# A vision tower's images transferred and embedded by halves, small scale arithmetic moved to GpSimd, and a new program order

### What is the reference?

```
h = patches(x) @ tok_W + tok_b + positions         # 37 tokens of 192 per image, one a class token
h = h + attention0(layernorm(h))                   # 12 heads of 64, causal softmax
h = h + ffn0(layernorm(h))                         # two quantised layers (below), silu gate between
h = h + attention1(layernorm(h))                   # rotary, erf weights instead of softmax
h = h + attention2(layernorm(h) * g1 + b1)         # softmax
h = h + moe(layernorm(h) * g2 + b2)                # 8 experts of 768, top 2

def bitlinear(x, w, g):
    n = x * rsqrt(mean(x * x) + 1e-6) * g
    s = 127 / max(max(abs(n)), 1e-5)               # one per row
    q = clip(round(n * s), -128, 127) / s
    sw = 1 / max(mean(abs(w)), 1e-5)
    return q @ (clip(round(w * sw), -1, 1) / sw).T
```

### What does the change do?

The image tensor is laid out by halves. The first half comes in two chunks of the contraction, as does the embedding weight, and the second half in one transfer behind the first two pieces of the attention weights. The second half's embedding is a step of TensorE's list, behind the first half's transposes; its normalisation on VectorE and GpSimd is also by steps. The matmuls of ones at the start are 24 of float32r with 148 columns instead of 12 of float32 with 128. In the quantised layers GpSimd, not VectorE, adds the epsilon to the variance (`root_rows`) and makes the output scale (`output_scale`). All four lists are in a new order.

```diff
-EARLY = 12
+EARLY = 24
     "tensor": """
-        qk0.0 turn1.23 scores0.0 val0.01 turn0.0 scores0.1 qk0.1 turn0.1 quant.0 keep_turn0_0.1 val0.23 scores0.2
-        weight0.01 scores0.3 turn0.2 oturn0.0 weight0.2 oproj0.0 turn0.3 oturn0.12 weight0.3 oproj0.1 oturn0.3 rturn.0
+        embed.1 qk0.0 turn1.23 scores0.0 val0.01 turn0.0 scores0.1 qk0.1 quant.0 turn0.1 keep_turn0_0.1 val0.23
+        weight0.01 scores0.2 oturn0.0 scores0.3 oproj0.0 turn0.2 oturn0.1 weight0.2 oproj0.1 oturn0.2 turn0.3 oproj0.2
...
     "vector": """
-        masks.0 qk0_out.0 softmax0.0 val0_out.0 rparts.0 val0_out.1 softmax0.1 qk0_out.1 mean.0 val0_out.2 ternary.0
+        sum1.2 masks.0 sum1.3 qk0_out.0 y1.23 softmax0.0 val0_out.01 softmax0.1 qk0_out.1 mean.0 val0_out.2 ternary.0
...
     "scalar": """
-        qk0_out.0 turn1_out.23 magnitude.0 rready.0 exp0.0 turn0_out.0 exp0.1 qk0_out.1 turn0_out.1 magic.0 high0.0123
+        qk0_out.0 turn1_out.23 exp0.0 turn0_out.0 magnitude.0 exp0.1 qk0_out.1 magic.0 turn0_out.1 rready.0 high0.0
...
     "gpsimd": """
-        bias.01 low0.0123 root1.012 root2.01 root1.3 rstd3.0 root2.2 rstd3.1 root2.3 keys1.0 rstd3.23 low1.0123 keys1.1
+        rstd1.2 bias.0 rstd1.3 low0.0 bias.1 low0.12 root1.0 low0.3 root1.1 dsc1.0 root1.2 dsc1.1 root2.0 dsc2.0 root2.1
...
-            for c in range(3):
-                sp.dma_start(xp[:, 2 * c:2 * c + 2, :], t["x"][:, 2 * c:2 * c + 2, :]).then_inc(IN[f"x{c}"], 16)
+            for c in range(2):
+                sp.dma_start(xp[:, 0, 3 * c:3 * c + 3, :], t["x"][:, 0, 3 * c:3 * c + 3, :]).then_inc(IN[f"x{c}"], 16)
...
                 if c == 1:
+                    sp.dma_start(xp[:, 1, :, :], t["x"][:, 1, :, :]).then_inc(IN["x2"], 16)
                     sp.dma_start(mask_in[:, :], t["masks"]).then_inc(IN["masks"], 16)
...
             def root_rows(i):
-                pool.wait_ge(F["var1"], i + 1)
+                pool.wait_ge(*after(L2, "mv", i))
+                nc.gpsimd.tensor_scalar(rq[0][:, i:i + 1], mv[:, i, 1:2], 1.0 + EPS_RMS, EPS_LN * EPS_RMS, ALU.mult, ALU.add
+                                        ).then_inc(pool_own, own_p.one())
+                pool.wait_ge(pool_own, own_p.n)
                 nc.gpsimd.tensor_tensor(rms[0][:, i:i + 1], rq[0][:, i:i + 1], halfneg[:, :], ALU.pow).then_inc(F["rms1"], 1)
...
+            def output_scale(k, i):
+                pool.wait_ge(F[f"am{k + 1}"], i + 1)
+                if i == 0:
+                    pool.wait_ge(Q["rec"], 2)
+                nc.gpsimd.tensor_tensor(dscale[k][:, i:i + 1], amaxc[k][:, i:i + 1], w127[0:R, k:k + 1], ALU.mult
+                                        ).then_inc(F[f"ds{k + 1}"], 1)
...
             for _ in range(EARLY):
-                nc.tensor.matmul(ps[:, 7, 0:128], ones[:, :], ones[:, :], start=True, stop=True)
-            for c in range(NK // 2):
-                pe.wait_ge(IN[f"x{c}"], 32)
-                for i in range(T):
-                    for k in (2 * c, 2 * c + 1):
-                        mm = nc.tensor.matmul(ps[0:R, 2 * i, 0:D], xp[:, k, cols(i)], wtok[:, k, :],
-                                              start=(k == 0), stop=(k == NK - 1))
-                    if k == NK - 1:
-                        mm.then_inc(TK["done"], 1)
+                nc.tensor.matmul(ps[:, 7, 0:HALF], ones_r[:, 0:128], ones_r[:, :], start=True, stop=True)
+            def embed(half):
+                for c in range(2):
+                    if half == 0:
+                        pe.wait_ge(IN[f"x{c}"], 32)
+                    elif c == 0:
+                        pe.wait_ge(IN["x2"], 16)
+                    for i in range(2):
+                        for k in range(3 * c, 3 * c + 3):
+                            mm = nc.tensor.matmul(ps[0:R, 4 * half + 2 * i, 0:D], xp[:, half, k, cols(i)], wtok[:, k, :],
+                                                  start=(k == 0), stop=(k == NK - 1))
+                        if c == 1:
+                            mm.then_inc(TK["done"], 1)
+
+            embed(0)
...
-                dve.wait_ge(*after(L2, "mv", i))
-                nc.vector.tensor_scalar(rq[0][:, i:i + 1], mv[:, i, 1:2], 1.0 + EPS_RMS, EPS_LN * EPS_RMS, ALU.mult, ALU.add
-                                        ).then_inc(F["var1"], 1)
...
-                nc.vector.tensor_scalar(dscale[k][:, a], amaxc[k][:, a], w127[0:R, k:k + 1], None, ALU.mult
-                                        ).then_inc(F[f"ds{k + 1}"], 1)
```

More of the change, by code:

```diff
@@ L54 @@
     "tensor": """
-        qk0.0 turn1.23 scores0.0 val0.01 turn0.0 scores0.1 qk0.1 turn0.1 quant.0 keep_turn0_0.1 val0.23 scores0.2
-        weight0.01 scores0.3 turn0.2 oturn0.0 weight0.2 oproj0.0 turn0.3 oturn0.12 weight0.3 oproj0.1 oturn0.3 rturn.0
-        oproj0.2 up.0 oproj0.3 rturn.1 keep_oturn0_2.2 up.1 rturn.2 keep_oturn0_3.4 up.2 keep_oturn0_3.94 hturn.0
-        keep_oturn0_3.2 down.0 keep_oturn0_3.4 hturn.1 keep_oturn0_3.2 down.1 rturn.3 keep_up_2.2 up.3 keep_up_2.7
-        turn3.01 proj1.0 hturn.23 keep_up_2.3 down.23 scores1.01 turn3.23 keep_down_2.8 weight1.0 proj1.1 weight1.1
@@ L60 @@
[L60 to L64, removed]
@@ L65 @@
-        logits.3
+        embed.1 qk0.0 turn1.23 scores0.0 val0.01 turn0.0 scores0.1 qk0.1 quant.0 turn0.1 keep_turn0_0.1 val0.23
+        weight0.01 scores0.2 oturn0.0 scores0.3 oproj0.0 turn0.2 oturn0.1 weight0.2 oproj0.1 oturn0.2 turn0.3 oproj0.2
+        rturn.0 weight0.3 rturn.1 up.01 keep_oturn0_2.2 oturn0.3 keep_oturn0_2.4 oproj0.3 keep_oturn0_2.3 rturn.2
+        keep_oproj0_2.6 hturn.0 up.2 down.0 keep_oturn0_3.5 hturn.1 keep_oturn0_3.2 down.1 keep_oturn0_3.1 rturn.3
+        keep_oproj0_3.2 up.3 keep_hturn_0.2 turn3.0 keep_up_2.92 turn3.1 proj1.0 hturn.23 keep_up_2.3 down.23 scores1.0
@@ new lines @@
+        keep_hturn_2.3 turn3.2 scores1.1 turn3.3 keep_down_2.3 weight1.0 proj1.1 oturn1.0 weight1.1 oproj1.0 scores1.2
+        oturn1.1 scores1.3 oproj1.1 keep_oturn1_0.1 weight1.2 keep_oturn1_0.5 weight1.3 keep_oturn1_0.3 oturn1.2 turn5.0
+        keep_oturn1_0.1 turn5.1 oproj1.2 oturn1.3 proj2.0 oproj1.3 keep_oturn1_1.1 scores2.0 turn5.2 scores2.1
+        keep_oturn1_2.6 turn5.3 turn2.0 proj2.1 weight2.0 scores2.2 turn2.1 scores2.3 weight2.1 oturn2.0 turn2.2
+        oturn2.1 keep_weight2_0.3 weight2.2 oproj2.0 turn2.3 oproj2.1 oturn2.2 weight2.3 turn6.0 keep_oturn2_0.3
@@ L66 @@
+        oproj2.2 oturn2.3 keep_oturn2_0.1 turn6.1 oproj2.3 logits.0 keep_oturn2_1.1 resid.01 logits.1 resid.2
+        keep_oturn2_2.1 turn6.2 keep_oturn2_2.5 logits.2 turn6.3 keep_oturn2_3.4 logits.3 resid.3
     """,
     "vector": """
-        masks.0 qk0_out.0 softmax0.0 val0_out.0 rparts.0 val0_out.1 softmax0.1 qk0_out.1 mean.0 val0_out.2 ternary.0
-        val0_out.3 softmax0.2 norm0.01 softmax0.3 norm0.2 res0.0 rows.0 scale1.0 int1.0 norm0.3 res0.1 rows.1 scale1.1
-        res0.2 int1.1 rows.2 scale1.2 gated.0 int1.2 root2.0 gated.1 scale2.0 root2.1 res0.3 int2.0 scale2.1 rows.3
@@ new lines @@
+        val0_out.3 norm0.01 softmax0.23 res0.0 rows.0 norm0.2 scale1.0 res0.1 rparts.0 rows.1 int1.0 scale1.1 int1.1
+        res0.2 rows.2 norm0.3 scale1.2 gated.0 root2.0 gated.1 scale2.0 int1.2 root2.1 int2.0 res0.3 scale2.1 rows.3
+        int2.1 scale1.3 int1.3 res_f.0 gated.2 y3.0 res_f.1 root2.2 y3.1 gated.3 scale2.2 root2.3 scale2.3 int2.23
+        proj1_out.0 res_f.23 y3.23 weigh1.01 norm1.0 proj1_out.1 norm1.1 res1.0 weigh1.2 res1.1 x1.0 weigh1.3 x1.1 y5.0
+        norm1.2 y5.1 norm1.3 res1.2 x1.2 y5.2 res1.3 x1.3 softmax2.0 y5.3 softmax2.12 norm2.01 softmax2.3 norm2.2 res2.0
@@ L75 @@
+        y6.0 res2.1 norm2.3 y6.1 low6.0 res2.2 low6.1 res2.3 y6.23 low6.23
     """,
     "scalar": """
-        qk0_out.0 turn1_out.23 magnitude.0 rready.0 exp0.0 turn0_out.0 exp0.1 qk0_out.1 turn0_out.1 magic.0 high0.0123
-        exp0.2 turn0_out.2 oturn0_out.0 exp0.3 turn0_out.3 oturn0_out.12 round1.0 oturn0_out.3 rturn_out.0 round1.1
-        gate_act.0 rturn_out.1 round1.2 gated.0 gate_act.1 rturn_out.2 gated.1 round2.0 gate_act.2 hturn_out.0 round2.1
-        round1.3 hturn_out.1 rturn_out.3 gated.2 gate_act.3 turn3_out.01 gated.3 round2.23 proj1_out.0 hturn_out.23
@@ new lines @@
+        oturn0_out.0 high0.123 exp0.2 turn0_out.2 exp0.3 oturn0_out.12 round1.0 turn0_out.3 round1.1 rturn_out.01
+        gate_act.0 round1.2 oturn0_out.3 gated.0 gate_act.1 gated.1 round2.0 rturn_out.2 hturn_out.0 round2.1 gate_act.2
+        hturn_out.1 round1.3 rturn_out.3 gated.2 turn3_out.0 gate_act.3 turn3_out.1 round2.2 gated.3 round2.3
+        proj1_out.0 hturn_out.23 erf1.0 high1.012 turn3_out.23 high1.3 erf1.1 oturn1_out.0 proj1_out.1 oturn1_out.1
+        erf1.23 oturn1_out.2 turn5_out.01 oturn1_out.3 proj2_out.0 turn5_out.2 exp2.0 turn5_out.3 turn2_out.0
@@ L85 @@
+        proj2_out.1 exp2.1 turn2_out.1 exp2.2 high2.01 oturn2_out.0 turn2_out.2 oturn2_out.1 exp2.3 high2.2 turn2_out.3
+        dup6.0 high6.0 oturn2_out.2 dup6.1 oturn2_out.3 high6.1 logits_out.0 gelu_set.0 dup6.2 high6.2 dup6.3 high2.3
```

(60 more changed lines are left out.)

### What does the profiler show before the change?

The page is one execution under the profiler, slowest core; times in us unless marked ns, Lnnn a source line. Parts: engine busy times, 40 slices in busy tenths (PEclk is TensorE's granted clock), DMA queues, the critical chain, the costliest instruction groups (busy, mean ns, idle before and its releaser), DMA issues.

```text
span 248.6 us, 4880 instructions; the slowest of 8 cores (240.3 to 248.6 us)
## 1 busy us (share of the span) xinstructions
PE 231.2 (93%) x1868; PEld 208.6 (84%) x1868; DVE 160.5 (65%) x371; ACT 125.2 (50%) x271; POOL 99.1 (40%) x133
## 2 busy tenths in 40 slices
PE   8978939999999989799899999979999999999994
PEld 8767429958988879698889999969999999999993
DVE  0073514169779988836773807695398999996673
ACT  2003082447438443902117655923497788786552
POOL 8353300008313241680521101883068988892000
PEclk9999965999999999999979999996799999999999
DMA  6999889600500000014000000032002464100001
GB/s 141 203 248 298 148 280 262 272 0 4 204 23 0 3 0 4 0 40 185 0 3 0 0 3 3 0 127 99 0 0 73 151 221 157 67 5 0 0 0 39
DMA packets 6703, 20.28 MB, mean 82 GB/s; under 512 B 1335, under 2 KB 3143, under 8 KB 6360
## 3 DMA queue, kind: packets, MB, share of 16 engines
q1 hardware_dynamic: 5864, 18.54, 23.8%
q0 software_dynamic: 384, 0.84, 2.4%
q10 hardware_dynamic: 432, 0.59, 0.9%
HBM read 19.74 MB, written 0.23 MB: 80 GB/s over the span
## 4 chain that ended last, share of the span: by engine, by line
PE 64%; DVE 13%; DMA 7%; SPq 6%; POOL 4%; issue 3%; ACT 2%; DVEq 0%; POOLq 0%; ACTq 0%
PE ps L770 14%; DMA select_in<-in_select_dram 7%; PE ps L495 5%; PE ps L496 5%; PE ps L779 3%; PE ps L638 3%; PE ps L570 3%; PE ps L558 3%; PE ps L780 3%; PE ps L786 3%; PE ps L784 3%; PE ps L785 3%; PE ps L731 2%; PE ps L499 2%; PE ps L500 2%
## 5 line engine op out<-in xcount | busy, mean ns | idle before, releaser
L432 POOL TENSOR_TENSOR e1l<-est,e1h 128x768 fp32r<-128x768 f32 x16 | 30.4, 1914 | 61.1 <-ACT e1h L940 61.1
L1387 DVE TENSOR_TENSOR gl<-graw,gh 128x296 fp32r<-128x296 f32 x48 | 39.3, 819 | 6.6 <-ACT gh L1029 5.8
L770 PE MATMUL ps<-xT,e1h 128*128 128x296 f32 x144 | 36.6, 318 | 0.0
L770 PE MATMUL ps<-xT,e1l 128*128 128x296 f32 x96 | 29.0, 313 | 0.0
L1029 ACT CAST gh<-graw 128x296 fp32r<-128x296 f32 x48 | 21.0, 438 | 13.0 <-PE ps L786 9.0
L770 PEld LDWEIGHTS ps<-xT,e1h 128*128 128x128 f32 x144 | 26.6, 203 | 0.2 <-issue 0.2
L495 PE MATMUL ps<-xf,w 128*128 128x148 f32 x108 | 24.4, 310 | 0.7 <-ACT xf L827 0.7
L1380 DVE TENSOR_TENSOR graw<-graw,ps 128x296 f32<-128x296 f32 x48 | 21.6, 453 | 3.6 <-PE ps L797 3.6
L1023 ACT ACTIVATE graw<-ps 128x296 f32<-128x296 f32 x48 | 19.9, 414 | 7.6 <-PE ps L770 7.6
L496 PE MATMUL ps<-xf,w 128*128 128x148 f32 x108 | 23.5, 301 | 0.0
L731 PE MATMUL ps<-ones 128*128 128x128 f32 x146 | 20.9, 286 | 0.0
(11 more groups left out here) (197 smaller groups left out, 543.4 us busy)
## 6 DMA issues: line engine op xcount, KB each, us to landing
est<-in_moe_dram SPq DMA_DIRECT2D x8, 768.0 KB, 4.5
est<-in_moe_dram SPq DMA_DIRECT2D x8, 576.0 KB, 5.8
w<-in_w_dram SPq DMA_DIRECT2D x1, 1152.0 KB, 9.5
win_in<-in_win_dram SPq DMA_DIRECT2D x1, 1024.0 KB, 10.2
w<-in_w_dram SPq DMA_DIRECT2D x5, 192.0 KB, 9.5
xp<-in_x_dram SPq DMA_DIRECT2D x3, 296.0 KB, 5.8
wtok<-in_wtok_dram ACTq DMA_DIRECT2D x3, 192.0 KB, 6.8
wo<-in_wo_dram SPq DMA_DIRECT2D x1, 576.0 KB, 18.6
```

The costliest lines, as they stand in the source:

```text
L432: nc.gpsimd.tensor_tensor(e1l[:, c, :], raw, e1h[:, c, :].bitcast(F32), ALU.subtract).then_inc(W["el"], 1)
L770: mm = nc.tensor.matmul(ps[:, 2 + j % 4, 0:N], wt, xT[:, k, :], start=(n == 0), stop=(n == 4))
L1387: nc.vector.tensor_tensor(gl[:, j % 3, :], graw[:, j % RING, :], gh[:, j % 3, :].bitcast(F32), ALU.subtract).then_inc(X["gl"], 1)
```

### How long did it take before?

| | before |
|---|---|
| median of 3 runs (lowest to highest) | 248.68 us (248.55 to 251.02) |
| the profiled execution: its time | 250.44 us |
| its span, slowest core (all cores 240.3 to 248.6) | 248.6 us |
| TensorE matmul busy | 231.2 us (93%) |
| VectorE busy | 160.5 us (65%) |
| ScalarE busy | 125.2 us (50%) |
| GpSimd busy | 99.1 us (40%) |

### What did the forecast say?

Bound by TensorE in program order and what blocks it; -1.5 (transposes, including the later projections) - 3.2 (clock) - 0.9 (quantised layers) = -5.6, so 243.1 us, with 0.5 kept back 243.6; range 240.0 to 247.3 us.

### What happened to the run time?

Faster: a run takes 1.0% less time than it did.

| | before | after |
|---|---|---|
| median of 14 runs each (us) | 250.64 | 247.28 |
| after / before, 95% interval | | 0.9896 [0.9852, 0.9940] |
| profiled execution: time / span of the slowest core | 250.44 / 248.6 | 246.92 / 245.1 |
| spans of the eight cores | 240.3 to 248.6 | 240.3 to 245.1 |

The kernel is 1.0% faster, about 2.6 us of 250; 5.1 us (2.0%) had been forecast. The ratio leaves out the executions in the chip's slower state, so it isn't the quotient of the two medians (0.987).

The account below looks back on a forecast made before the run.

Parts of the forecast that it names:

- -1.5 us by the first transposes: First attention: transposes directly after the value projections, near 33.8 us instead of 35.31; the path goes from +2.7 to -1.5 us.
- -3.2 of slow clock behind them: After TensorE's 4.16 us idle, slices ran at clock 0.5 and 0.6; without the idle about 3.2 us come back.
- -0.9 in the quantised layers: VectorE loses twelve small instructions, counted as 0.1 us each, 1.1 us; 0.2 is given back to GpSimd's latency.
- 0.5 us back for the reshuffled order later on: Allowance against the summed gain for the new order of later steps, moving the forecast from 243.1 to 243.6 us.
- The later start of the projections, +2.7 us: Query and key projections start at 19.6 us instead of 16.93, behind the second half's embedding: a loss of 2.7 us.
- rows 0.6 us sooner and 4.2 us of embedding in front: Before the projections: normalised rows come only about 0.6 us sooner; the second half's 4.2 us of embedding stand in front.
- VectorE's sum of positions and bias still waited for a transfer: First half's embedding done near 11 us, but VectorE still waits for the position table until 12.01 us.
- the idle time between the halves: Strongest slower case: TensorE idle about 11 to 14.5 us lowers the clock, scores await late rows, about 251 us; slower 0.07.
- The exponentials and the clock behind them, -4.2 us and -3.2 us against that start: First exponentials ahead of weight sums and router's copy: path from +2.7 to -1.5 us, plus 3.2 us of slow clock regained.

### Why was the prediction wrong in size?

The forecast was 243.6 us, -5.1; measured were about -2.6 us (0.9896 [0.9852, 0.9940]). The direction came as forecast. The failed step is the sum. It added up what the slowest core of one execution would save (-1.5 us by the first transposes, -3.2 of slow clock behind them, -0.9 in the quantised layers), took that as the kernel's saving, and kept only "0.5 us back for the reshuffled order later on".

- *The main cause.* The time is that of the slowest of eight cores, and the stall that the sum removed was that of a few. In the kernel before TensorE waited 4.2, 3.0 and 2.2 us for the first exponentials on three cores, and 0.4 us or less on the other five. The core whose rows were read came out as summed up to the next attention, which it reached 5.9 us sooner (98.7 to 92.8), and ended 8.0 us sooner (248.6 to 240.6). But a core without any such wait had ended at 244.5 us, so that taking off the stall could give 4.1 us there at most; and the median core reached the next attention 0.4 us later than before. After the change a core that had waited 0.2 us was the slowest, at 245.1 us. Which core is the slowest differs between executions: over twelve others of the kernel before, the slowest ended at a median of 247.6 us and the next at 246.6, so that a loss of the slowest core alone is worth about 1 us. With ScalarE's new order alone the kernel took 0.9864 [0.9775, 0.9954], no less gain than the whole change shows; with the old order put back into the changed kernel it took 0.9876 [0.9795, 0.9957], since the later projections hide the stall as well.
- *What then sets the time.* Ahead of the experts every core loses time that differs from core to core: TensorE's granted clock stands at 0.5 for 6.8 to 17.1 us after the change, longest on its slowest core, and for 6.8 to 13.7 us before. The sum had nothing for this stretch but its 0.5 us; from the next attention to the end the latest core took 1.7 us longer than before. In both kernels GpSimd subtracts expert weights while VectorE normalises for the experts. Before, a VectorE instruction of 0.41 us took 1.58 us beside it and TensorE idled 1.5 us; after, one of about 0.4 us took 2.92 us and TensorE idled 2.0 us, and the clock fell. Moving that one GpSimd step earlier in the changed kernel, with nothing else changed, gave 0.9613 [0.9566, 0.9660] of the kernel before, a clock that stayed at 1.0 there, and cores that end at 234.7 to 238.2 us instead of 240.3 to 245.1. So some 7 us lay in this stretch of the changed kernel, more than what its gain fell short by, and the change had not shortened the low clock there: over the eight cores it is 89 us, before 85.
- *The later start of the projections, +2.7 us*: 3.2 us on the median core (16.6 to 19.8). The forecast's own terms give that and not 2.7: rows 0.6 us sooner and 4.2 us of embedding in front make 3.6, less the 0.4 us for which the projections had waited. VectorE's sum of positions and bias still waited for a transfer, as foretold, by the profile that of the bias. The clock fell for 3.4 us near 15 us on three of eight cores, as the forecast feared of the idle time between the halves; but before the change it fell as long near 17 us, on three cores too. With the images embedded whole again the projections started 2.7 us sooner, of which 1.4 us was left at the first transposes.
- *The exponentials and the clock behind them, -4.2 us and -3.2 us against that start*: right in kind, for the core whose rows were read. Its first transposes came 1.4 us sooner (35.3 to 33.9; -1.5 was forecast), and from there to the next attention it gained 4.4 us, against 3.2 and 0.9. That these fit is in part luck: the clock had stood at 0.5 until 8.3 us behind that start, which at half the speed is an estimated 4.1 us and not 3.2, and this made up for the next term, which came out too large.
- *The quantised layers, -0.9 us*: mis-sized. Put back on VectorE, the small instructions lengthened that stretch by 0.3 us. (Twelve at 0.1 us are also 1.2, not the 1.1 that the forecast counted.)

What stays open: where the 2.6 us that were gained come from. Behind the next attention the median core gained 2.4 us, and the clock no longer falls at 115 to 126 us on any core, where before it fell for 3.4 to 6.8 us on all. Which step of the new order does that was not tried alone; with ScalarE's new order alone it still fell there on all cores. Nor was the GpSimd step of the kernel before moved alone.

### What carries over to other kernels?

Where the slowest of several cores counts, look at the same wait on all of them before you subtract it: what one core loses may be no more than the distance to the next-slowest. Look for an instruction whose time is several times that of its like, and for what the engine beside it runs in that moment; an off-path step of 1.8 us that is moved a few places ahead in its engine's list can be worth more than a re-planned stage. Where the clock falls behind a wait of TensorE, as it did here behind one of 2.0 us, price the wait with the slow stretch behind it.

### What did the runs show of the hardware?

The VectorE instruction that took 2.92 us reads two tensors from SBUF (`x` and `gains`), and so does GpSimd's subtraction beside it; with the subtraction moved away it took 0.41 us. The Trainium skill (SBUF — State Buffer, section "Who interferes with whom") says that a VectorE instruction with two SBUF inputs contends with a GpSimd instruction that reads SBUF; the traces agree, with 2.92 against 0.41 us. The same section of the Trainium skill says that issue order, not the operation's shape, decides who blocks. Here VectorE's record starts 0.91 us before GpSimd's subtraction (150.96 and 151.87 us) and 0.36 us before the GpSimd step ahead of it, just as in the run where it took 0.41 us, and it is VectorE that waits; GpSimd's spans are rough, and the measurement decides.

The clock's low stretch differed from 6.8 to 17.1 us between eight cores that run the same program with the same 2.0 us wait ahead of it, and was missing on all of them where the longest wait of TensorE there was 0.5 us.
